# Newton's last product as a second column factor of the layer norms, and gamma in the group norm's centring

### What does this kernel compute?

```
x = L0_conv(x)                        # linear attention with softplus, residual
x = L1_conv(x)                        # group norm (32 groups), gamma/beta, 8-head attention, residual
t = to_tokens(x)                      # 256 tokens x 128 features
t = t + L2_attn(ln_t(t))              # single-head attention
t = t + L2_ffn(ln_t(t))               # 8 experts, top 2, gelu
t = t + L3_attn(ln_t(t))              # 8 heads of width 128
t = t + L3_ffn(ln_t(t))               # Haar transform, gelu MLP, inverse transform

group norm: xn = (x - mean) * rsqrt(var + 1e-5) * gamma + beta   # per channel: gamma, beta
ln_t(v):    (v - mean(v)) / sqrt(var(v) + 1e-5)                  # per token
```

### What was edited?

In the layer norms, the refined value is no longer multiplied out. VectorE computes t2 = y0 t1 for both chunks in one `tensor_tensor`, then for each chunk root = t2 y0 + 1.5, and the normalisation multiplies by two columns, root and y0. The same holds for `psum_s`. In the group norm, gamma moves from a product with y0 into the centring on ScalarE, xc = gamma x - gamma mean, with gamma as the scale and -gamma mean as the bias.

```diff
@@ group norm, ScalarE and VectorE
-            act.activation(xc[:, :], x1[:, :], ACT.Identity, bias=nmean[:, :]).then_inc(xc_done, 1)
+            act.activation(xc[:, :], x1[:, :], ACT.Identity, scale=bcol(B_GNG), bias=nmean[:, :]).then_inc(xc_done, 1)
...
-            dve.tensor_scalar(nmean[:, :], gmv[:, 0:1], -1.0, None, ALU.mult).then_inc(nmean_done, 1)
+            dve.tensor_scalar(nmean[:, :], gmv[:, 0:1], -1.0, bcol(B_GNG), ALU.mult, ALU.mult).then_inc(nmean_done, 1)
 
             y = y0[:, GN, 0:1]
             dve.wait_ge(gy0_done, 1)
-            dve.tensor_scalar(gy[:, :], y, bcol(B_GNG), None, ALU.mult)
             st.link(dve.tensor_scalar(t2[:, GN, 0:1], y, y, t1[:, GN, 0:1], ALU.mult, ALU.mult))
-            dve.tensor_scalar(gsc[:, :], t2[:, GN, 0:1], 1.5, gy[:, :], ALU.add, ALU.mult).then_inc(gsc_done, 1)
+            dve.tensor_scalar(gsc[:, :], t2[:, GN, 0:1], 1.5, y, ALU.add, ALU.mult).then_inc(gsc_done, 1)
@@ inverse_deviation(k, src), layer norms
-                steps = (1 + 3 * NCH) * (k - 1) + 1 + NCH
+                steps = (2 + 2 * NCH) * (k - 1)
                 dve.wait_ge(y0_done[k - 1], 1)
-                dve.wait_ge(root_done, steps - NCH)
-                for c in range(NCH):
-                    y = y0[:, k, c:c + 1]
-                    dve.scalar_tensor_tensor(t2[:, k, c:c + 1], y, y, t1[:, k, c:c + 1], ALU.mult, ALU.mult).then_inc(root_done, 1)
-                for c in range(NCH):
-                    dve.wait_ge(root_done, steps + c + 1)
-                    dve.scalar_tensor_tensor(rstd[:, k, c:c + 1], t2[:, k, c:c + 1], 1.5, y0[:, k, c:c + 1], ALU.add,
-                                             ALU.mult).then_inc(root_done, 1)
+                dve.wait_ge(root_done, steps + 1)
+                dve.tensor_tensor(t2[:, k, :], y0[:, k, 0:NCH], t1[:, k, :], ALU.mult).then_inc(root_done, 1)
+                dve.wait_ge(root_done, steps + 2 + NCH)
+                for c in range(NCH):
+                    dve.tensor_scalar(root[:, k, c:c + 1], t2[:, k, c:c + 1], y0[:, k, c:c + 1], 1.5, ALU.mult,
+                                      ALU.add).then_inc(root_done, 1)
+
+            def by_deviation(k, c, dst, src):
+                dve.wait_ge(root_done, (2 + 2 * NCH) * (k - 1) + 2 + NCH + c + 1)
+                return dve.tensor_scalar(dst, src, root[:, k, c:c + 1], y0[:, k, c:c + 1], ALU.mult, ALU.mult)
 
             def normalise(k, dst, f0):
                 for c in range(NCH):
-                    wait_deviation(k, c)
-                    dve.tensor_scalar(dst[:, c, f0:C], centred[:, c, f0:C], rstd[:, k, c:c + 1], None, ALU.mult).then_inc(norm_done[k - 1], 1)
+                    by_deviation(k, c, dst[:, c, f0:C], centred[:, c, f0:C]).then_inc(norm_done[k - 1], 1)
@@ LNF
             for c in range(NCH):
-                wait_deviation(LNF, c)
-                dve.tensor_scalar(psum_s[:, c, :], in_s[:, S_PSUM2:S_PSUM2 + P // 2], rstd[:, LNF, c:c + 1], None, ALU.mult).then_inc(psum_done, 1)
+                by_deviation(LNF, c, psum_s[:, c, :], in_s[:, S_PSUM2:S_PSUM2 + P // 2]).then_inc(psum_done, 1)
```

More of the change, by code:

```diff
@@ L125, in build @@
         lnv, y0 = sb("lnv", [P, 5, NCH]), sb("y0", [P, 5, NCH])
-        t1, t2, rstd = sb("t1", [P, 5, NCH]), sb("t2", [P, 5, NCH]), sb("rstd", [P, 5, NCH])
+        t1, t2, root = sb("t1", [P, 5, NCH]), sb("t2", [P, 5, NCH]), sb("root", [P, 5, NCH])
         gst, gmv = sb("gst", [P, G4, NSTAT]), sb("gmv", [P, 2])
-        gy, gsc = sb("gy", [P, 1]), sb("gsc", [P, 1])
+        gsc = sb("gsc", [P, 1])
         nmean = sb("nmean", [P, 1])
@@ L1141, in inverse_deviation @@
                     dve.tensor_scalar(centred[:, c, :], src(c), mv[:, k, c, 0:1], None, ALU.subtract).then_inc(root_done, 1)
-                steps = (1 + 3 * NCH) * (k - 1) + 1 + NCH
+                steps = (2 + 2 * NCH) * (k - 1)
                 dve.wait_ge(y0_done[k - 1], 1)
-                dve.wait_ge(root_done, steps - NCH)
+                dve.wait_ge(root_done, steps + 1)
+                dve.tensor_tensor(t2[:, k, :], y0[:, k, 0:NCH], t1[:, k, :], ALU.mult).then_inc(root_done, 1)
+                dve.wait_ge(root_done, steps + 2 + NCH)
                 for c in range(NCH):
-                    y = y0[:, k, c:c + 1]
-                    dve.scalar_tensor_tensor(t2[:, k, c:c + 1], y, y, t1[:, k, c:c + 1], ALU.mult, ALU.mult).then_inc(root_done, 1)
-                for c in range(NCH):
-                    dve.wait_ge(root_done, steps + c + 1)
-                    dve.scalar_tensor_tensor(rstd[:, k, c:c + 1], t2[:, k, c:c + 1], 1.5, y0[:, k, c:c + 1], ALU.add,
-                                             ALU.mult).then_inc(root_done, 1)
-            def wait_deviation(k, c):
-                dve.wait_ge(root_done, (1 + 3 * NCH) * (k - 1) + 1 + 2 * NCH + c + 1)
+                    dve.tensor_scalar(root[:, k, c:c + 1], t2[:, k, c:c + 1], y0[:, k, c:c + 1], 1.5, ALU.mult,
[3 more added lines that the diff above has]
+                return dve.tensor_scalar(dst, src, root[:, k, c:c + 1], y0[:, k, c:c + 1], ALU.mult, ALU.mult)
             def normalise(k, dst, f0):
                 for c in range(NCH):
-                    wait_deviation(k, c)
-                    dve.tensor_scalar(dst[:, c, f0:C], centred[:, c, f0:C], rstd[:, k, c:c + 1], None, ALU.mult).then_inc(norm_done[k - 1], 1)
+                    by_deviation(k, c, dst[:, c, f0:C], centred[:, c, f0:C]).then_inc(norm_done[k - 1], 1)
             def tokens(c):
```

### What did one profiled run look like?

One profiled execution on the slowest core, in us unless ns is written; L12 is line 12 of the kernel. 1 busy time (PEld: TensorE's weight loads), 2 busy tenths in 40 slices (PEclk: granted clock), 3 DMA queues, 4 the chain that ended last, 5 costly groups with the idle time before them and its releaser, 6 DMA issues.

```text
span 90.7 us, 1868 instructions; the slowest of 8 cores (89.9 to 90.7 us)
## 1 busy us (share of the span) xinstructions
PE 82.8 (91%) x655; PEld 73.2 (81%) x655; DVE 59.3 (65%) x200; ACT 49.5 (55%) x132; POOL 29.0 (32%) x60
## 2 busy tenths in 40 slices
PE   5899987899999899999999999999999999998680
PEld 5796785797765887788999998789998999986670
DVE  4354361689736578695772568956799698895820
ACT  4121154527661537343987669416989697943650
POOL 6060069999995039200000000000524444400000
PEclk9999999999999999999999999999999999999999
DMA  3799999996000000000000000000000000000001
GB/s 20 253 230 270 322 300 327 325 306 239 15 0 11 0 4 4 0 0 0 0 7 0 0 0 0 0 0 7 0 0 0 4 0 0 0 0 7 0 0 58
DMA packets 2059, 6.15 MB, mean 68 GB/s; under 512 B 241, under 2 KB 1026, under 8 KB 1794
## 3 DMA queue, kind: packets, MB, share of 16 engines
q1 hardware_dynamic: 2048, 6.03, 22.1%
q10 hardware_dynamic: 2, 0.00, 0.0%
HBM read 5.90 MB, written 0.13 MB: 66 GB/s over the span
## 4 chain that ended last, share of the span: by engine, by line
PE 67%; DVE 13%; ACT 7%; issue 4%; DMA 4%; POOL 1%; ACTq 0%; DVEq 0%
PE PS L664 7%; PE PS L395 4%; DMA in_a<-dram_a 4%; PE PS L447 3%; PE PS L483 3%; PE PS L496 3%; ACT p L969 2%; PE PS L740 2%; PE PS L648 2%; PE PS L461 2%; PE PS L653 2%; PE PS L649 2%; PE PS L580 2%; PE PS L438 2%; PE PS L774 2%
## 5 line engine op out<-in xcount | busy, mean ns | idle before, releaser
L386 POOL TENSOR_SCALAR p<-p,rr 128x256 f32<-128x256 f32 x14 | 6.5, 480 | 34.6 <-DVE rr L1290 34.5
L395 PE MATMUL PS<-zeros 128*128 128x128 f32 x86 | 14.1, 314 | 1.1 <-POOL zeros L336 1.1
L395 PEld LDWEIGHTS PS<-zeros 128*128 128x128 f32 x86 | 12.9, 226 | 2.2 <-POOL zeros L336 1.1
L664 PE MATMUL PS<-w,hT 128*128 128x128 f32 x64 | 8.4, 278 | 0.0
L664 PEld LDWEIGHTS PS<-w,hT 128*128 128x128 f32 x64 | 7.7, 192 | 0.5 <-issue 0.5
L969 ACT ACTIVATE p<-PS,mn 128x256 f32<-128x256 f32 x16 | 7.5, 481 | 0.6 <-DVE mn L1276 0.6
L1251 DVE SCALAR_TENSOR_TENSOR tok<-PS,comb,tok 128x128 f32<-128x128 f32 x16 | 4.9, 346 | 4.1 <-PE PS L664 4.0
L940 ACT ACTIVATE hT<-PS,in_b 128x256 f32<-128x256 f32 x16 | 6.6, 470 | 1.8 <-PE PS L664 1.7
L377 POOL TENSOR_TENSOR w_hi<-w,zeros 128x256 fp32r<-128x256 f32 x8 | 5.9, 742 | 4.7 <-DVE xs L1160 4.7
L358 POOL TENSOR_TENSOR wfold<-wraw 128x1143 f32<-128x1143 f32 x3 | 6.3, 2085 | 0.0
L378 POOL TENSOR_TENSOR w_lo<-w,w_hi 128x256 fp32r<-128x256 f32 x8 | 5.9, 735 | 0.6
(11 more groups left out here) (258 smaller groups left out, 217.6 us busy)
## 6 DMA issues: line engine op xcount, KB each, us to landing
w<-dram_w SPq DMA_DIRECT2D x2, 1024.0 KB, 14.9
wraw<-dram_wv SPq DMA_DIRECT2D x1, 576.0 KB, 6.4
woT<-dram_wo SPq DMA_DIRECT2D x1, 576.0 KB, 8.3
wraw<-dram_wq SPq DMA_DIRECT2D x1, 576.0 KB, 9.7
wraw<-dram_wk SPq DMA_DIRECT2D x1, 576.0 KB, 10.9
wf1raw<-dram_wf SPq DMA_DIRECT2D x1, 256.0 KB, 15.6
wf<-dram_wf SPq DMA_DIRECT2D x1, 256.0 KB, 15.7
in_b<-dram_b SPq DMA_DIRECT2D x1, 251.5 KB, 3.7
```

Source lines behind the costliest of these rows:

```text
L386: i = pool.tensor_scalar(p3[:, h % 2, c, :], p3[:, h % 2, c, :], rr3[:, h, c:c + 1], 0.0, ALU.mult, ALU.add)
L395: pe.matmul(PS[:, bank, 0:P], zeros[:, 0:P], zeros[:, 0:P], start=True, stop=True)
L664: i = pe.matmul(PS[:, bank, at:at + C], hT[:, e % 2, hc, P * c:P * c + P], w2[:, e, hc, :], start=(hc == 0), stop=(hc == HC - 1))
```

### How fast was the old version?

| | before |
|---|---|
| time, median of 3 runs | 92.43 us (92.11 to 92.46) |
| the profiled execution's own time | 92.54 us |
| its span, slowest of 8 cores | 90.7 us (the cores: 89.9 to 90.7) |
| TensorE (PE) busy | 82.8 us, 91% |
| VectorE (DVE) busy | 59.3 us, 65% |
| ScalarE (ACT) busy | 49.5 us, 55% |
| GpSimd (POOL) busy | 29.0 us, 32% |
| granted TensorE clock | 1.0 in every core |
| chain of waits that ended last | PE 67%, DVE 13%, ACT 7%, issue 4%, DMA 4%, POOL 1% |

### Faster or slower?

The edit hardly moved the run time (+0.31%).

The changed kernel took 92.60 us as median of 20 runs, the kernel before 92.39 us in 20 runs beside it. The ratio is 1.0031, with a 95% interval of 1.0019 to 1.0044: slower by 0.29 us (0.18 to 0.41), clear of noise and small. The ratio is that of the fast runs, so two of the changed kernel's 20, with 94.18 and 94.27 us, are left out. The medians by themselves lie 0.21 us apart, which is inside the interval.

The account below looks back on a forecast made before the run. The prediction took a chain of tiny VectorE instructions, with TensorE waiting for normalised tokens, as the bound. It summed +0.20 against -0.13 to about +0.05 us, allowing for overlap, and forecast 92.45 us, range 92.1 to 92.8.

Parts of the forecast that it names:

- The group norm's term: Group norm: without the product with gamma everything up to xn starts 0.13 us earlier, ScalarE's longer centring staying off the path.
- the layer norms' term: Layer norms: the second column factor makes the normalisations slower, +0.20 us over all the norms together.
- The refinement: Layer norms, first t to first normalisation: three instructions in series take 0.43 to 0.49 us against 0.46; nothing gained.
- The price of a second column factor: Layer norms: each normalisation grows by about 0.05 us, as t with two took 0.26 and gy with one 0.21.
- What a stage pays: Norms ahead of the experts and the 8-head attention: each pays 0.05 us for the second column factor.
- LN2: Norm ahead of the single-head attention: hides the normalisation's growth of about 0.05 us behind TensorE's other work.
- The last norm (LNF): Last norm: pays about 0.10 us, since two products of psum_s and two of xf stand ahead of VectorE's copies.
- The way to a slower kernel: Normalisations with two column factors lose the fast rate: 0.12 us more each, 0.5 together, 92.95 us; slower by over 0.5%: 0.09.

### Why was the prediction right, and where it was off?

The main cause of the outcome is the second column factor in VectorE's normalisations. Put alone into the kernel before, as a column of ones, it made it slower by 0.40% (0.25 to 0.56%), 92.86 against 92.49 us; with the product with y0 left out of the changed kernel's normalisations, that one was 0.30% faster than the kernel before (92.24 us). A new refinement in strict series, the other suspect, is in the second of these kernels and not in the first.

**The total.** It was forecast as 92.45 us in 92.1 to 92.8, with "within 0.5%" at 0.85 and a slight lean to slower. It measured 92.60 us, 0.31% slower. Direction and class held; the size was 0.29 us where the sum gave about +0.05. That sum was +0.20 for the layer norms less 0.13 for the group norm, so 0.07, and 92.45 is only 0.02 above the 92.43 us that it started from. The group norm's term came true, and the layer norms' term was half of what they cost: with the layer norms' part alone the kernel took 92.85 us, 0.40 us slower. That the time still fell into the class is owed to its width.

**The group norm.** One small instruction less ahead of xn was to give 0.13 us, with ScalarE's centring growing to 0.60 us off the path. It gave 0.125 us in the trace, the centring took 0.59 us and ended before the scale it waits with, and with this part alone the kernel took 92.28 us against 92.49, ratio 0.9973 (0.9959 to 0.9988). Right.

**The refinement.** Three steps strictly in series were to take as long as four that overlap, 0.43 to 0.49 us against 0.46. They took 0.45 (58.34 to 58.79 in the third layer norm). Right: one instruction fewer is worth little where it overlapped the other chunk's.

**The price of a second column factor.** The forecast was about 0.05 us for each instruction, read from a one-column product that took 0.26 us with two and 0.21 with one. It was 0.062: 280 ns became 342 at 128 columns and 248 became 310 at 64. Nearly right. It is the column and not the second operation that costs: of the 128x1 instructions, one with two operations on constants took 156 ns and one with a single such operation 154 (the last section has the lines). Wider ones were not compared so.

**What a stage pays.** This term of the sum was mis-sized: "LN2 hides that behind TensorE's other work; LNE and LN3 pay 0.05 each" (the norms ahead of the single-head attention, the experts and the 8-head attention). A stage does not pay one such instruction but two. The second chunk's normalisation starts 0.06 us later, since the first one occupies VectorE longer, and takes 0.06 us longer itself; the pair went from 0.48 to 0.60 us. What stands behind it needs both chunks: the first query matmul of the third layer norm came 0.12 us later after the norm's Ln (2.31 to 2.43 us), the router's matmul in the experts' norm 0.11 (2.36 to 2.47).

**LN2 was not free.** The step that this norm hides the price behind TensorE's other work failed: nothing of it was hidden. TensorE multiplies zeros there until the first chunk arrives. But from the start of the first normalisation to the first transpose (L595) it was 32.94 - 32.61 = 0.33 us and is 32.52 - 32.12 = 0.40 (0.34 and 0.40 as medians of the cores), and to VectorE's copy of the second chunk's transpose it was 33.51 - 32.61 = 0.90 and is 33.14 - 32.12 = 1.02: one price for the first chunk and two for the second, as in the other norms. The kernel before:

```profile
30.41 0.52 DVE L1131 BATCH_NORM_STATS2 stat<-PS 128x6 f32<-128x128 f32 x2 [0.55 <-PE PS L575]
...
32.61 0.48 DVE L1160 TENSOR_SCALAR xs<-centred,rstd 128x127 f32<-128x127 f32 x2
32.94 0.53 PE L595 MATMUL PS<-in_b,xs 128*128 128x128 f32 x2
33.51 0.29 DVE L1180 COPY x<-PS 128x128 f32<-128x128 f32 x1 [0.42 <-PE PS L595]
34.82 0.38 ACT L919 COPY out_w<-PS 128x258 f32<-128x258 f32 x1 [0.41 <-PE PS L607]
```

The changed kernel:

```profile
29.96 0.52 DVE L1130 BATCH_NORM_STATS2 stat<-PS 128x6 f32<-128x128 f32 x2 [0.55 <-PE PS L575]
...
32.12 0.60 DVE L1153 TENSOR_SCALAR xs<-centred,root,y 128x127 f32<-128x127 f32 x2
32.52 0.58 PE L595 MATMUL PS<-in_b,xs 128*128 128x128 f32 x2
33.14 0.29 DVE L1178 COPY x<-PS 128x128 f32<-128x128 f32 x1 [0.42 <-PE PS L595]
34.46 0.37 ACT L919 COPY out_w<-PS 128x258 f32<-128x258 f32 x1 [0.46 <-PE PS L607]
```

ScalarE's copy `out_w` shows the whole price still, 34.82 - 32.61 = 2.21 us against 34.46 - 32.12 = 2.34, and from it to the next norm it takes 4.79 us in both kernels. The stage as a whole lost 0.09 us, and not 0.12, because VectorE reached the first normalisation earlier behind the bn_stats, 32.12 - 29.96 = 2.16 us against 32.61 - 30.41 = 2.20. About half of that is the refinement (0.44 against 0.46 here) and half an earlier centring, which the kernel with the group norm's part alone shows too; why is not known. With the column of ones in the kernel before this stage lost 0.135 us.

**The last norm (LNF).** About 0.10 us was forecast, for a queue of two products of `psum_s` and two of `xf` ahead of VectorE's copies; at the forecast's own price four instructions are 0.20. Measured from the norm's Ln (83.49 us before, 83.31 after), the last of the four ended 0.24 us later (1.84 and 2.08), the MLP's matmul (L823) started 0.12 later and the last addition 0.08. The number is near, in part by luck, and the path is not shown: in both kernels L823 starts 0.12 us behind TensorE's last product with `xf` (85.72 and 85.65 us), so it may follow that product and not the copies. The kernel before:

```profile
84.86 0.47 DVE L1160 TENSOR_SCALAR xf<-centred,rstd 128x128 f32<-128x128 f32 x2
85.84 1.14 PE L823 MATMUL PS<-xsum,wf 128*128 128x128 f32 x8
```

The changed kernel:

```profile
84.79 0.60 DVE L1153 TENSOR_SCALAR xf<-centred,root,y 128x128 f32<-128x128 f32 x2
85.77 1.09 PE L823 MATMUL PS<-xsum,wf 128*128 128x128 f32 x8
```

With the terms of the traces (group norm, LN2, the experts' norm, the third layer norm, the last norm up to L823 and what follows it) the sum is -0.125 + 0.09 + 0.11 + 0.12 + 0.12 - 0.04 = +0.275 us.

**The way to a slower kernel.** The forecast's rival was that two column factors cost the instruction its fast rate, for 92.95 us. The rate stayed: 64 more columns cost 33 ns, 32 before. The changed kernel stayed 0.35 us below that time, and what it lost it lost by a price that is fixed for each instruction. The kernel before with a column of ones came to 92.86 us by that price alone, so a time near the rival's would not have shown the rival.

### What carries over to other kernels?

Folding a small product into a later instruction is not free when that instruction is itself on the path: here the second column operand of a VectorE instruction cost about 0.06 us, and leaving out a 128x1 instruction that overlapped its neighbour was worth 0.01 to 0.02. Count a fixed price once for each instruction that stands in a row on the engine, then follow the last chunk, not the first, also where TensorE is busy with zeros. Take apart a change that has two halves: here the group norm alone gained 0.27%, and the layer norms took 0.43% away.

### What did the runs show of the hardware that was not expected?

The column operands of VectorE's `tensor_scalar` cost about the same at each width seen here: 128x1 took 0.154 to 0.156 us with none, 0.203 to 0.214 with one and 0.263 to 0.272 with two, 128x64 took 0.248 with one and 0.310 with two, and 128x128 took 0.280 and 0.343. A second operation without a column cost nothing at 128x1. In the kernel before, these three have two operations on constants, one on a constant, and one with a column:

```profile
L1064 DVE TENSOR_SCALAR t<-gmv x1: 156/156/156, 12.7 to 12.7; 128x1 f32<-128x1 f32 x1
L1065 DVE TENSOR_SCALAR nmean<-gmv x1: 154/154/154, 12.9 to 12.9; 128x1 f32<-128x1 f32 x1
L1070 DVE TENSOR_SCALAR gy<-y,in_b x1: 214/214/214, 13.4 to 13.4; 128x1 f32<-128x1 f32 x1
```

In the changed kernel, this one has two operations, one with a column and one on a constant:

```profile
L1147 DVE TENSOR_SCALAR root<-t,y x8: 203/208/214, 31.9 to 84.2; 128x1 f32<-128x1 f32 x8
```

Two equal normalisations in a row start 0.20 us apart with one column and 0.26 with two (0.48 less 0.28, 0.60 less 0.34), so the whole price shows in the start of the next instruction too, and is not overlapped with the one before.
